# Exponent arguments of the first mLSTM tile of each batch made by TensorE in the score banks; the other three tiles keep the broadcast of M, in one 24 KB buffer

## The chip, the cores and the metric

The kernel runs on one core of a Trainium2 chip. The metric is the device time of one execution in microseconds (us), lower is better. The kernel before took 1408.21 us (median of three runs, 1406.31 to 1415.27). All engine work below is in fp32 unless a row says otherwise.

## The reference

Four layers follow each other, each added to x (4 batches x 512 tokens x 512 features): an mLSTM cross attention, a mixture of experts (16 experts, top 4, and a shared one), a sigmoid attention and a gated feed-forward. The change touches the first. Cut to what matters:

```python
ig = (x @ Wi + bi); fg = (x @ Wf + bf)          # per batch, head and token
log_f_cum = cumsum(log_sigmoid(fg))
log_D = where(ltr, log_f_cum_s - log_f_cum_t, -inf) + ig_t
max_log_D = max(log_D, axis=-1)
D = exp(log_D - max_log_D)
qk = einsum('bhsd,bhtd->bhst', qh, kh) / sqrt(dh)
C = qk * D
normalizer = maximum(abs(C.sum(-1)), exp(-max_log_D))
h = einsum('bhst,bhtd->bhsd', C / (normalizer + EPS), vh)
hn = (h - mean(h)) * rsqrt(var(h) + EPS) * ln_scale   # over the 32 features of a head
```

There are 16 heads of 32 features. With A_t = ig_t - log_f_cum_t and M_s = the running maximum of A up to s, the exponent of D is A_t - M_s, and D is zero for t > s.

## The kernel before

The kernel is one program in which each engine has its own instruction list, kept in step by semaphores. Its stages are closed by `stage_end`, at which all five engines wait for each other. Stage 0 (to 66.9 us of the profiled span) norms x, transposes it, and makes the gates: `Aq` (A) and `Mq` (M), heads on partitions and 512 tokens along the row, and `WQ`, `WK` and others from them. SyncE (its rows are SPq) issues the DMAs: `M_dram<-Mq` and `W_dram<-WQ` are written to memory, so that they can be read back as broadcasts.

Stage 1 (66.9 to 202.6 us) is the mLSTM. It runs over 16 tiles t of 128 queries, 4 tiles to a batch of 512 tokens; t // 4 is the batch b and t % 4 the chunk c within it. The part within a chunk uses a 128x128 matrix D per head; earlier chunks come in through a state of 32x32 per head. For each tile, in the order of its engine's list:

- SyncE loads `Mb` (M of 16 heads x 256 tokens, the same on all 128 partitions, 2 MB a transfer, two buffers, every second tile: L496), `cx` (the 128 context rows, L500), and once a batch `WQb` (four transfers, L505).
- Exponent arguments `Dm = A_t - M_s`: VectorE (DVE) for heads 0 to 8 (`exponents`, L1183), GpSimd (POOL) for heads 9 to 11 (`some_args`, L670), and ScalarE (ACT) makes exp and argument at once for heads 12 to 15 (`decays`, L851), then the exp of the first twelve (L856). POOL zeroes what is above the diagonal (`causal`, affine select, L677) and so releases `D_ready`.
- TensorE (PE): `state_of` (L1699), `earlier` (L1708, the state of earlier chunks), `turn_heads` of the tile before (L1728), `scores_of` the next tile (L1686), `within` (L1719, which reads Cm). The scores of 16 heads fill four PSUM banks, `BANK[i]` for heads i, i+4, i+8, i+12.
- DVE: `weights` (L1194), four SCALAR_TENSOR_TENSOR, one a bank, `Cm = scores * Dm`, each releases `C_ready`; `state_part` (L1204 or L1206 and L1207); `keep_heads` of the tile before (L1211, L1213); `exponents` two tiles ahead; `variance` (L1218).
- ACT: `squares` of the tile before (L873), `keep_hT` (L843), `spread_state` (L866), `decays` two tiles ahead.
- POOL: `some_args`, `weighted_k` (L654), `values` (L646), `scaled_q` (L662), `causal`.

`exponents(t + 2)` stands ahead of `weights(t + 1)` in DVE's list, so a late `Mb` for tile 2 holds up the weights of tile 1. `Dm` and `Cm` have two buffers each, by the parity of t. Below, W(t) is the start of `weights(t)`, the first row of L1194 for a tile.

Of the kernel before, what the change touches and what calls it, by code (L numbers as in the profile page):

```python
# [116 lines left out]
def build(nc, x, ctx, ctxT, Wi, bi, Wf, bf, ln_scale, router_wT, e_bias, gate_upT, downT,  # L117
          w_gateT, w_upT, w_downT, out):
    with ExitStack() as stack:
# [25 lines left out]
        M_dram = nc.dram_tensor("M_dram", (P, S), F32, kind="Internal").ap()  # L145
        W_dram = nc.dram_tensor("W_dram", (P, S), F32, kind="Internal").ap()
# [30 lines left out]
        Mb = a1b("Mb", [P, 2, NH, 2 * P])  # L177
        WQb = a1b("WQb", [P, NG, S])
# [284 lines left out]
        def _(sp):  # L463
# [14 lines left out]

            sp.wait_ge(aM_ready, 1)
# [8 lines left out]
            for t in range(NT):  # L488
                b, c, p = place(t)
                if c % 2 == 0:  # L490
                    m = t // 2 % 2
                    if t >= 4:
                        sp.wait_ge(dve_args, t - 2)
                        sp.wait_ge(pool_args, t - 2)
                        sp.wait_ge(act_decays, t - 2)
                    sp.dma_start(Mb[:, m], M_dram[b * 32:b * 32 + NH, c * P:(c + 2) * P].unsqueeze(0).to_broadcast([P, NH, 2 * P])).then_inc(Mb_loaded[m], 16)  # L496
                if t >= 2:
                    sp.wait_ge(w_ready, t - 1)
                    sp.wait_ge(kw_ready, states(t - 2) + 1 if (t - 2) % CPB < CPB - 1 else states(t - 2))
# [109 lines left out]
        def _(pool):  # L609
# [14 lines left out]
            stage_end(pool, 0)  # L624


            pool.memset(St[:, :, :, :], 0.0)
            pool.memset(w[:, :, :, :], 1.0)
            steps(pool.memset(turn[:, :, :], 0.0))
            for i in range(HPG):  # L630
# [6 lines left out]
                                         base=1 - DH, pattern=[[0, 1]], channel_multiplier=1))  # L637
            pool.sem_inc(consts_ready, 1)
# [25 lines left out]
            def some_args(t):  # L664
                b, c, p = place(t)
                pool.wait_ge(Mb_loaded[t // 2 % 2], 16 * (t // 4 + 1))
# [3 lines left out]
                pool.tensor_tensor(Dm[:, p, hs], bc(tk[:, 2, c, b * 32 + DH_END:b * 32 + PH_END], [P, PH_END - DH_END, P]),  # L670
                                   Mb[:, t // 2 % 2, hs, c % 2 * P:(c % 2 + 1) * P], ALU.subtract).then_inc(pool_args, 1)

            def causal(t):
                p = t % 2
                pool.wait_ge(act_decays, t + 1)
                pool.wait_ge(decays_made, t + 1)
                pool.affine_select(out=Dm[:, p], in_=Dm[:, p], compare_op=ALU.is_ge, fill=0.0,  # L677
                                   base=0, pattern=[[0, NH], [1, P]], channel_multiplier=-1).then_inc(D_ready, 1)

            for t in range(NT):  # L680
                some_args(t)
# [117 lines left out]
        def _(act):  # L799
# [38 lines left out]
            act.wait_ge(consts_ready, 2)  # L838

# [5 lines left out]
            def decays(t):  # L845
                b, c, p = place(t)
                act.wait_ge(Mb_loaded[t // 2 % 2], 16 * (t // 4 + 1))
                if t >= 2:
                    act.wait_ge(C_ready, HPG * (t - 1))
                for h in range(PH_END, NH):  # L850
                    ins = act.activation(Dm[:, p, h], Mb[:, t // 2 % 2, h, c % 2 * P:(c % 2 + 1) * P], ACT.Exp,  # L851
                                         bias=tk[:, 2, c, b * 32 + h:b * 32 + h + 1], scale=-1.0)
                ins.then_inc(act_decays, 1)
                act.wait_ge(dve_args, t + 1)
                act.wait_ge(pool_args, t + 1)
                act.activation(Dm[:, p, 0:PH_END], Dm[:, p, 0:PH_END], ACT.Exp).then_inc(decays_made, 1)  # L856

# [17 lines left out]
            for t in range(2):  # L875
                decays(t)
# [244 lines left out]
        def _(dve):  # L1121
# [55 lines left out]
            def exponents(t):  # L1177

                b, c, p = place(t)
                dve.wait_ge(Mb_loaded[t // 2 % 2], 16 * (t // 4 + 1))  # L1180
                if t >= 2:
                    dve.wait_ge(C_ready, HPG * (t - 1))
                dve.tensor_tensor(Dm[:, p, 0:DH_END], bc(tk[:, 2, c, b * 32:b * 32 + DH_END], [P, DH_END, P]),  # L1183
                                  Mb[:, t // 2 % 2, 0:DH_END, c % 2 * P:(c % 2 + 1) * P], ALU.subtract).then_inc(dve_args, 1)
# [35 lines left out]
            exponents(0)  # L1220
            exponents(1)
            for t in range(NT):
# [5 lines left out]
                if t + 2 < NT:  # L1228
# [400 lines left out]
        def _(pe):  # L1629
# [48 lines left out]

            def scores_of(t):
# [330 lines left out]
```

## Time and profile before

| | us |
|---|---|
| median of three runs | 1408.21 |
| the profiled execution, device time | 1411.6 |
| its span, first to last instruction | 1409.8 |
| stage 0 of it | 0 to 66.9 |
| stage 1 of it (mLSTM) | 66.9 to 202.6 |
| the rest (experts, sigmoid attention, feed-forward) | 202.6 to 1409.8 |

Busy over the span: PE 1217.3 us (86%), DVE 798.7 (57%), ACT 682.6 (48%), POOL 815.1 (58%). A row of a timeline gives the start, the duration in us, engine, line, operation, what it writes and reads, how many instructions were merged into the row, and in brackets how long the engine had been idle before it and what ended that. Rows that were merged overlap a little, so an engine's rows can sum to slightly more than the time.

### The profile page before, as it was taken

The numbers are of one execution on the slowest core, as the hardware profiler recorded it, in microseconds if no ns is written. First come the engines' busy times: TensorE is split into PE (matmuls) and PEld (weight loads), VectorE is DVE, ScalarE is ACT, GpSimd is POOL, SyncE is SP. The second block draws the span as 40 slices with busy tenths as digits, with TensorE's granted clock in tenths as the row PEclk, the third lists the DMA queues.
The fourth block names the chain that finished last, engine by engine and source line by source line (L and its number), as shares of the span: only waits on it lengthen the run. The fifth ranks groups of instructions, "written<-read, shape, count | busy, mean of one in ns | idle before, by whom it ended". The sixth has DMA issues, their size and how long they took to land. (4 is left out here: it accounts for less than half of the span.)

```text
span 1409.8 us, 21698 instructions
## 1 busy us (share of the span) xinstructions
PE 1217.3 (86%) x7384; PEld 1008.3 (72%) x7384; DVE 798.7 (57%) x1229; ACT 682.6 (48%) x1110; POOL 815.1 (58%) x467
## 2 busy tenths in 40 slices
PE   5446636977999999999982899999999999999999
PEld 2236526856788888888762687878878787878887
DVE  5469995596444444444446468554774578562223
ACT  1446636634676667667651443633353433532331
POOL 0089943125767767667634278637874678635562
PEclk9779976999999999999996999999999999999999
DMA  7188710322899999899975244126521453123221
GB/s 251 40 242 237 218 61 17 120 75 68 260 292 293 294 283 300 272 297 280 265 258 179 82 157 148 47 75 221 174 84 45 165 194 134 45 76 119 105 90 45
DMA packets 100867, 232.92 MB, mean 165 GB/s; under 512 B 14400, under 2 KB 30784, under 8 KB 100800
## 3 DMA queue, kind: packets, MB, share of 16 engines
q1 hardware_dynamic: 88160, 190.59, 41.6%
q0 software_dynamic: 12640, 41.43, 10.2%
q8 instruction: 43, 0.70, 0.2%
q14 instruction: 24, 0.20, 0.0%
HBM read 198.42 MB, written 33.55 MB: 165 GB/s over the span
## 5 line engine op out<-in xcount | busy, mean ns | idle before, releaser
L707 POOL TENSOR_TENSOR gu_lo<-gu_raw,gu_hi 128x1536 fp32r<-128x1536 f32 x49 | 171.0, 3491 | 114.0 <-ACT gu_hi L910 105.5
L761 POOL TENSOR_TENSOR wgu_lo<-wgu_raw,wgu_hi 128x2048 fp32r<-128x2048 f32 x31 | 143.7, 4635 | 140.8 <-ACT wgu_hi L1021 140.8
L1640 PE MATMUL pB<-gu_hi,x_hi 128*128 128x384 f32 x440 | 160.0, 364 | 3.1 <-POOL gu_lo L707 2.4
L1641 PE MATMUL pB<-gu_lo,x_hi 128*128 128x384 f32 x440 | 150.3, 342 | 0.0
L1642 PE MATMUL pB<-gu_hi,x_lo 128*128 128x384 f32 x440 | 150.2, 341 | 0.0
L1361 DVE TENSOR_TENSOR x_lo<-pA,x_hi 128x512 fp32r<-128x512 f32 x110 | 75.8, 690 | 128.5 <-ACT x_hi L922 128.4
L1549 DVE TENSOR_TENSOR fsg<-fsg,pB 128x512 f32<-128x512 f32 x64 | 42.7, 682 | 169.7 <-ACT fsg L1075 169.7
L1470 DVE SCALAR_TENSOR_TENSOR X<-G,ck,X 128x512 f32<-128x512 f32 x56 | 114.1, 2038 | 37.9 <-DMA G<-Ys,slot 36.5
L771 POOL TENSOR_TENSOR fh_lo<-fsg,fh_hi 128x512 fp32r<-128x512 f32 x64 | 84.6, 1344 | 74.0 <-ACT fh_hi L1080 73.9
L727 POOL DMA_INDIRECT xr<-Xt,rowtok x94 | 98.4, 1047 | 22.5 <-issue 17.5
L1640 PE MATMUL pA<-r_hi,wgu_hi 128*128 128x512 f32 x256 | 100.7, 394 | 8.7 <-DVE fsg L1549 5.8
L1075 ACT ACTIVATE fsg<-pA 128x512 f32<-128x512 f32 x64 | 37.8, 596 | 141.3 <-PE pB L1642 141.1
L1642 PE MATMUL pA<-r_hi,wgu_lo 128*128 128x512 f32 x256 | 100.1, 391 | 0.0
L1641 PE MATMUL pA<-r_lo,wgu_hi 128*128 128x512 f32 x256 | 100.1, 391 | 0.0
L1642 PE MATMUL pB<-r_hi,wgu_lo 128*128 128x512 f32 x256 | 99.6, 389 | 0.0
L1640 PE MATMUL pB<-r_hi,wgu_hi 128*128 128x512 f32 x256 | 99.6, 389 | 0.0
L1641 PE MATMUL pB<-r_lo,wgu_hi 128*128 128x512 f32 x256 | 99.6, 389 | 0.0
L922 ACT ACTIVATE x_hi<-pA 128x512 fp32r<-128x512 f32 x110 | 66.1, 602 | 67.9 <-PE pA L1788 67.6
L766 POOL TENSOR_TENSOR wdn_lo<-wdn_raw,wdn_hi 128x1024 fp32r<-128x1024 f32 x31 | 77.9, 2513 | 23.5 <-ACT wdn_hi L1028 23.5
L1640 PEld LDWEIGHTS pB<-gu_hi,x_hi 128*128 128x128 f32 x440 | 85.0, 193 | 5.5 <-POOL gu_lo L707 2.7
L944 ACT ACTIVATE yo<-pD 128x512 f32<-128x512 f32 x110 | 59.7, 595 | 55.9 <-PE pD L1819 55.8
L1641 PEld LDWEIGHTS pB<-gu_lo,x_hi 128*128 128x128 f32 x440 | 85.1, 193 | 0.0
(348 smaller groups left out, 3287.9 us busy)
## 6 DMA issues: line engine op xcount, KB each, us to landing
gu_raw<-gate_upT SPq DMA_DIRECT2D x49, 768.0 KB
Ys<-yo SPq DMA_DIRECT2D x94, 256.0 KB, 4.6
Mb<-M_dram SPq DMA_DIRECT2D x8, 2048.0 KB, 11.5
wgu_raw<-w_gateT SPq DMA_DIRECT2D x32, 512.0 KB, 3.6
wgu_raw<-w_upT SPq DMA_DIRECT2D x32, 512.0 KB, 4.5
wdn_raw<-w_downT SPq DMA_DIRECT2D x32, 512.0 KB, 3.9
dn_raw<-downT SPq DMA_DIRECT2D x98, 128.0 KB
dn_raw<-downT SPq DMA_DIRECT2D x49, 192.0 KB
```

The costliest lines, as they stand in the source:

```text
L707: pool.tensor_tensor(gu_lo[:, p], gu_raw[:, p], gu_hi[:, p].bitcast(F32), ALU.subtract).then_inc(gw_lo, 1)
L727: pool.indirect_dma_start(out=xr[:, p, q, :], out_offset=None, in_=Xt, in_offset=bass.IndirectOffsetOnAxis(ap=rowtok[:, r:r + 1], axis=0)) ...
L761: pool.tensor_tensor(wgu_lo[:, p], wgu_raw[:, p], wgu_hi[:, p].bitcast(F32), ALU.subtract).then_inc(wgu_lo_made, 1)
L766: pool.tensor_tensor(wdn_lo[:, p], wdn_raw[:, p], wdn_hi[:, p].bitcast(F32), ALU.subtract).then_inc(wdn_lo_made, 1)
L771: pool.tensor_tensor(fh_lo[:, v % 2, j], fsg[:, j], fh_hi[:, v % 2, j].bitcast(F32), ALU.subtract).then_inc(fh_lo_ready, 1)
L922: act.activation(flat(x_hi[:, q]), pA[:, q], ACT.Copy).then_inc(x_hi_e, 1)
L944: act.activation(yo[:, q], pD[:, q], ACT.Copy).then_inc(y_e, 1)
L1361: dve.tensor_tensor(flat(x_lo[:, q]), pA[:, q], flat(x_hi[:, q]).bitcast(F32), ALU.subtract).then_inc(x_lo_e, 1)
L1470: ins = dve.scalar_tensor_tensor(out=X[:, t, :], in0=g_rows(t, k), scalar=ck[:, t, k:k + 1], in1=X[:, t, :], op0=ALU.mult, op1=ALU.add)
L1640: pe.matmul(out_, ah, bh, start=c == 0, stop=False)
L1641: pe.matmul(out_, ah, bl, start=False, stop=False)
L1642: ins = pe.matmul(out_, al, bh, start=False, stop=c == n - 1)
```

## The change

Tiles 0, 4, 8 and 12 (chunk 0 of each batch) no longer use `Mb`. Their arguments are made by PE as a matmul with 5 rows: four rows hold A of four heads (against rows that are 1 for one head and 0 for the others), the fifth holds -1 against M. So four matmuls of 128x512 outputs, one per score bank, give the arguments of all 16 heads in the banks in which the scores of the same tile are put afterwards. ACT takes the exp out of each bank in one instruction, POOL selects each bank's heads in one instruction, and PE may put the scores into a bank once its exp is done.

`A_rows` and `M_rows` hold the operands for all batches. POOL sets their constants in stage 0 (one memset each, 128x512 and 128x2048, and four affine selects of 32x2048), where it also makes `St` and `turn` now; the memset of `w` stays in stage 1. SyncE writes `Aq` to memory too and loads the A and M rows in eight small DMAs. `Mb` is one buffer with chunks 1 to 3 of a batch, loaded in two parts: chunk 1 (1 MB, in pieces of 512 bytes) and chunks 2 and 3 (2 MB, pieces of 1 KB). For batch 0 the first part is issued at the end of stage 0. For later batches it is issued in the batch before (at c = 2), and the second part behind `WQb` at c = 0.

The core of the diff:

```diff
+            def load_Mb(b, part):
+                c, n = (1, 1) if part == 0 else (2, 2)
+                if b >= 1:
+                    done_ = from_Mb(CPB * (b - 1) + c + n - 1) + 1
...
+            sp.wait_ge(rows_ready, 1)
             sp.wait_ge(aM_ready, 1)
             sp.dma_start(M_dram, Mq[:, :]).then_inc(M_stored, 16)
+            sp.dma_start(A_dram, Aq[:, :]).then_inc(A_stored, 16)
+            sp.wait_ge(M_stored, 16)
+            load_M()
+            sp.wait_ge(A_stored, 16)
+            load_A()
             sp.wait_ge(exps_ready, 1)
             sp.dma_start(W_dram, WQ[:, :]).then_inc(W_stored, 16)
-            sp.wait_ge(M_stored, 16)
+            load_Mb(0, 0)
             sp.wait_ge(W_stored, 16)
             stage_end(sp, 0)
...
+            for t in range(2):
+                load_cx(t)
+            load_WQ(0)
+            load_Mb(0, 1)
...
             def causal(t):
                 p = t % 2
+                if t % CPB == 0:
+                    for i in range(HPG):
+                        pool.wait_ge(exps_made, HPG * (t // CPB) + i + 1)
+                        ins = pool.affine_select(out=Dm[:, p, i::HPG], in_=Dm[:, p, i::HPG], compare_op=ALU.is_ge, fill=0.0,
+                                                 base=0, pattern=[[0, NG], [1, P]], channel_multiplier=-1)
+                    ins.then_inc(D_ready, 1)
...
             for t in range(NT):
-                some_args(t)
+                if t % CPB > 0:
+                    some_args(t)
...
+            def first_decays(t):
+                p = t % 2
+                if t >= 2:
+                    act.wait_ge(C_ready, HPG * (t - 1))
+                for i in range(HPG):
+                    act.wait_ge(args_done, HPG * (t // CPB) + i + 1)
+                    act.activation(Dm[:, p, i::HPG], BANK[i].rearrange("p (j s) -> p j s", j=NG), ACT.Exp).then_inc(exps_made, 1)
...
                 if t >= 1:
                     squares(t - 1)
+                if (t + 1) % CPB == 0 and t + 1 < NT:
+                    first_decays(t + 1)
                 keep_hT(t)
...
-            exponents(0)
             exponents(1)
...
-                if t + 2 < NT:
+                if t + 2 < NT and (t + 2) % CPB > 0:
                     exponents(t + 2)
...
+            def args_of(t):
+                b, c, p = place(t)
+                for i in range(HPG):
+                    rows = slice(DH * i, DH * i + HPG + 1)
+                    if t >= 1:
+                        pe.wait_ge(C_ready, HPG * (t - 1) + i + 1)
+                    pe.matmul(BANK[i], A_rows[rows, b], M_rows[rows, b].rearrange("p j s -> p (j s)"), start=True, stop=True).then_inc(args_done, 1)
...
                 if t + 1 < NT:
-                    scores_of(t + 1)
-                within(t)
+                    if (t + 1) % CPB == 0:
+                        args_of(t + 1)
+                        within(t)
+                        scores_of(t + 1)
```

Where it moves instructions. First PE's list in iteration 3, around the end of batch 0 (pA and pC are the score banks, pD the head sums, pB the turned heads). Before, the scores of tile 4 stand ahead of `within(3)`:

```order
L1728 MATMUL pB<-turn,hTs 128x132 [waits hs_ready,hT_kept]
L1728 MATMUL pB<-turn,hTs 128x132 x3
L1686 MATMUL pA<-qT,ctxTb 128x128 [waits C_ready]
L1686 MATMUL pA<-qT,ctxTb 128x128
L1686 MATMUL pC<-qT,ctxTb 128x128 x2
...
L1719 MATMUL pD<-Cm,w 32x128 [waits C_ready,hT_kept,w_ready]
L1719 MATMUL pD<-Cm,w 32x128 x15
```

The same place in the changed kernel:

```order
L1813 MATMUL pB<-turn,hTs 128x132 [waits hs_ready,hT_kept]
L1813 MATMUL pB<-turn,hTs 128x132 x3
L1760 MATMUL pA<-M_rows,A_rows 128x512 [waits C_ready] x2
L1760 MATMUL pC<-M_rows,A_rows 128x512 [waits C_ready] x2
L1804 MATMUL pD<-Cm,w 32x128 [waits C_ready,hT_kept,w_ready]
L1804 MATMUL pD<-Cm,w 32x128 x15
L1771 MATMUL pA<-qT,ctxTb 128x128 [waits exps_made,C_ready]
L1771 MATMUL pA<-qT,ctxTb 128x128 [waits exps_made]
L1771 MATMUL pC<-qT,ctxTb 128x128 [waits exps_made] x2
```

The four argument matmuls stand behind `turn_heads(2)`, and the scores of tile 4 have moved behind `within(3)` and wait for ACT's four exps.

Second POOL's list at the same place, from tile 4's first instruction on, before:

```order
L670 TENSOR_TENSOR Dm<-tk,Mb 128x384 [waits C_ready,Mb_loaded0]
L654 TENSOR_TENSOR kw<-cx,tk 128x512 [waits st_done,cx_loaded0]
L646 TENSOR_TENSOR w<-cx 128x16x31 [waits intra_done,cx_loaded0]
L677 AFFINE_SELECT Dm<-Dm 128x2048 [waits decays_made,act_decays]
L670 TENSOR_TENSOR Dm<-tk,Mb 128x384 [waits C_ready,Mb_loaded0]
```

and in the changed kernel:

```order
L714 TENSOR_TENSOR kw<-cx,tk 128x512 [waits st_done,cx_loaded0]
L706 TENSOR_TENSOR w<-cx 128x16x31 [waits intra_done,cx_loaded0]
L738 AFFINE_SELECT Dm<-Dm 128x4x128 [waits exps_made] x4
L730 TENSOR_TENSOR Dm<-tk,Mb 128x384 [waits C_ready,Mb_loaded0]
```

The arguments of tile 4 are gone from POOL, and its one select is four, each behind an exp.

Third SyncE's list from the end of stage 0 to the last load of batch 0's M, before:

```order
L480 DMA M_dram<-Mq 128x512 [waits aM_ready]
L482 DMA W_dram<-WQ 128x512 [waits exps_ready]
L496 DMA Mb<-M_dram 128x16x256 [waits W_stored,M_stored,stage_done0]
L500 DMA cx<-ctx 128x512
L505 DMA WQb<-W_dram 32x4x512 x4
L500 DMA cx<-ctx 128x512
L496 DMA Mb<-M_dram 128x16x256
```

and in the changed kernel:

```order
L526 DMA M_dram<-Mq 128x512 [waits aM_ready,rows_ready]
L527 DMA A_dram<-Aq 128x512
L504 DMA M_rows<-M_dram 1x16x128 [waits M_stored]
L504 DMA M_rows<-M_dram 1x16x128 x3
L499 DMA A_rows<-A_dram 4x4x128 [waits A_stored]
L499 DMA A_rows<-A_dram 4x4x128 x3
L533 DMA W_dram<-WQ 128x512 [waits exps_ready]
L513 DMA Mb<-M_dram 128x16x128
L518 DMA cx<-ctx 128x512 [waits W_stored,stage_done0]
L518 DMA cx<-ctx 128x512
L522 DMA WQb<-W_dram 32x4x512 x4
L513 DMA Mb<-M_dram 128x16x256
```

Ten DMAs are new ahead of the stage's end (the copy of A, eight small loads and the first half-size part of `Mb`); behind it stand both `cx`, `WQb` and the 2 MB part.

## Rows read from the trace of the kernel before

**Rows 1.** Windows: PE, PEld, DVE, ACT, POOL busy (instructions), granted clock, DMA share, GB/s
```profile
160.00:180.00 20.00, 12.91 (x328) 11.43 (x328) 19.18 (x29) 13.17 (x30) 18.93 (x13) 1.00 0.64 179
110.00:112.00 2.00, 2.00 (x40) 1.74 (x40) 2.00 (x3) 0.00 (x0) 2.00 (x2) 0.50 1.09 349
```

**Rows 2.** Waits in stage 1: who waited for whom, total us, times, longest
```profile
DVE Dm L1183 <- DMA Mb<-M_dram: 17.8, 3, 14.1
```

**Rows 3.** Timeline of SyncE (issue of DMAs), end of stage 0 and batches 0 and 1
```profile
57.06 0.34 SPq L480 DMA_DIRECT2D M_dram<-Mq  x1
61.73 0.34 SPq L482 DMA_DIRECT2D W_dram<-WQ  x1
...
101.38 1.75 SPq L505 DMA_DIRECT2D WQb<-W_dram  x4
```

**Rows 4.** Timeline of DVE, batch 0
```profile
76.73 4.11 DVE L1183 TENSOR_TENSOR Dm<-tk,Mb 128x1152 f32<-128x1152 f32 x2 [14.11 <-DMA Mb<-M_dram]
...
89.99 1.36 DVE L1183 TENSOR_TENSOR Dm<-tk,Mb 128x1152 f32<-128x1152 f32 x1 [3.54 <-DMA Mb<-M_dram]
91.27 1.28 DVE L1194 SCALAR_TENSOR_TENSOR Cm<-pA,Dm 128x512 f32<-128x512 f32 x2
```

**Rows 5.** DMA issues: tile, queue, count, KB each, median us from issue to landing
```profile
wg<-Wi SPq DMA_DIRECT2D x1, 96.0 KB, 5.5
M_dram<-Mq SPq DMA_DIRECT2D x1, 256.0 KB, 2.0
```

**Rows 6.** The instructions of Mb: time from issue to landing
```profile
DMA to landing us min/median/max: 9.7/11.5/16.4
```

**Rows 7.** Timeline of POOL, the selects of tiles 0 and 1
```profile
81.67 2.00 POOL L677 TENSOR_SCALAR_AFFINE_SELECT Dm<-Dm 128x2048 f32<-128x2048 f32 x1
...
87.62 2.01 POOL L677 TENSOR_SCALAR_AFFINE_SELECT Dm<-Dm 128x2048 f32<-128x2048 f32 x1
```

**Rows 8.** The instructions of Dm: count, ns min/median/max, first and last start
```profile
L670 POOL TENSOR_TENSOR Dm<-tk,Mb x16: 822/1922/1992, 76.7 to 180.2; 128x384 f32<-128x384 f32 x16
L1183 DVE TENSOR_TENSOR Dm<-tk,Mb x16: 1358/2068/2924, 76.7 to 179.3; 128x1152 f32<-128x1152 f32 x16
```

**Rows 9.** Timeline of DVE: W(4), W(6), exponents, W(8), W(10)
```profile
112.04 1.27 DVE L1194 SCALAR_TENSOR_TENSOR Cm<-pA,Dm 128x512 f32<-128x512 f32 x2
...
127.51 1.27 DVE L1194 SCALAR_TENSOR_TENSOR Cm<-pA,Dm 128x512 f32<-128x512 f32 x2
...
132.91 1.98 DVE L1183 TENSOR_TENSOR Dm<-tk,Mb 128x1152 f32<-128x1152 f32 x1
...
140.57 1.27 DVE L1194 SCALAR_TENSOR_TENSOR Cm<-pA,Dm 128x512 f32<-128x512 f32 x2
...
154.74 1.27 DVE L1194 SCALAR_TENSOR_TENSOR Cm<-pA,Dm 128x512 f32<-128x512 f32 x2
```

**Rows 10.** Timeline of ACT and PE between W(6) and W(8)
```profile
130.03 0.38 PE L1686 MATMUL pA<-qT,ctxTb 32*128 32x128 f32 x2 [0.98 <-DVE Cm L1194]
...
131.14 1.08 PE L1719 MATMUL pD<-Cm,w 128*32 128x128 f32 x32
...
132.28 0.60 ACT L843 ACTIVATE hTs<-pD 128x512 f32<-128x512 f32 x1 [2.21 <-PE pD L1719]
...
134.13 1.13 PE L1708 MATMUL pD<-qs,St 128*128 128x128 f32 x8 [1.91 <-ACT St L866]
135.09 1.07 PE L1728 MATMUL pB<-turn,hTs 128*128 128x132 f32 x8
```

**Rows 11.** Timeline of PE in stage 0: four fp32 matmuls of 512 columns
```profile
44.51 3.65 PE L1667 MATMUL pD<-qT,wg 128*64 128x512 f32 x8
```

**Rows 12.** Timeline of ACT and DVE in stage 0, POOL at its end
```profile
65.94 0.89 ACT L835 ACTIVATE decP<-pC 32x64 f32<-32x64 f32 x4 [0.73 <-PE pC L1675]
...
66.92 0.52 POOL L627 MEMSET St<- 128x512 f32 x1 [62.81 <-ACTq L343]
...
11.97 0.43 DVE L1140 TENSOR_TENSOR wg<-wg 128x256 f32<-128x256 f32 x1 [11.97 <-DMA lnb<-ln_scale]
```

More of the change, by code:

```diff
@@ L176, in build @@
         a1b = Arena(nc, a1.at)
-        Mb = a1b("Mb", [P, 2, NH, 2 * P])
-        WQb = a1b("WQb", [P, NG, S])
         cx = a1b("cx", [P, 2, E])
@@ L192, in build @@
         rec = a1b("rec", [P, NT, NH])
+        a1c = Arena(nc, max(a1a.at, a1b.at))
+        Mb = a1c("Mb", [P, NH, (CPB - 1) * P])
+        A_rows = a1c("A_rows", [P, B, P])
+        M_rows = a1c("M_rows", [P, B, NG, P])
+        WQb = a1c("WQb", [P, NG, S])
+        St = a1c("St", [P, NG, HPG, DH])
+        turn = a1c("turn", [P, HPG, V1])
         a2 = Arena(nc, keep.at)
@@ new lines, in _ @@
+            for t in range(2):
+                load_cx(t)
+            load_WQ(0)
+            load_Mb(0, 1)
+            for t in range(2, NT):
+                b, c, p = place(t)
+                sp.wait_ge(w_ready, t - 1)
+                sp.wait_ge(kw_ready, states(t - 2) + 1 if (t - 2) % CPB < CPB - 1 else states(t - 2))
+                load_cx(t)
+                if c == 0:
+                    sp.wait_ge(qs_ready, (CPB - 1) * b)
+                    load_WQ(b)
+                if b + 1 < B and c == 2:
+                    load_Mb(b + 1, 0)
+                if b >= 1 and c == 0:
+                    load_Mb(b, 1)
@@ L623, in _ @@
             pool.sem_inc(consts_ready, 1)
-            stage_end(pool, 0)
+            pool.memset(A_rows[:, :, :], -1.0)
+            steps(pool.memset(M_rows[:, :, :, :], 0.0))
+            for i in range(HPG):
+                rows = M_rows[DH * i:DH * (i + 1)]
+                ins = pool.affine_select(out=rows, in_=rows, compare_op=ALU.not_equal, fill=1.0,
+                                         base=0, pattern=[[0, B], [-1, NG], [0, P]], channel_multiplier=1)
+                if i < HPG - 1:
+                    steps.tell(ins)
+                else:
+                    steps(ins)
+            pool.sem_inc(rows_ready, 1)
             pool.memset(St[:, :, :, :], 0.0)
-            pool.memset(w[:, :, :, :], 1.0)
             steps(pool.memset(turn[:, :, :], 0.0))
@@ L873, in squares @@
                 act.activation(sq[:, :, :].rearrange("p (j h) e -> p j h e", j=2), OUT[:, :, :, 0:DH], ACT.Square).then_inc(sq_ready, 1)
-            for t in range(2):
-                decays(t)
+            first_decays(0)
+            decays(1)
             for t in range(NT):
@@ L1227, in _ @@
                     keep_heads(t - 1)
-                if t + 2 < NT:
+                if t + 2 < NT and (t + 2) % CPB > 0:
                     exponents(t + 2)
@@ L1676, in _ @@
             stage_end(pe, 0)
+            def args_of(t):
+                b, c, p = place(t)
+                for i in range(HPG):
+                    rows = slice(DH * i, DH * i + HPG + 1)
+                    if t >= 1:
+                        pe.wait_ge(C_ready, HPG * (t - 1) + i + 1)
+                    pe.matmul(BANK[i], A_rows[rows, b], M_rows[rows, b].rearrange("p j s -> p (j s)"), start=True, stop=True).then_inc(args_done, 1)
             def scores_of(t):
```

84 lines of the change are left out of this document (51 added, 33 removed).

## The prediction

> **What bounds the kernel now.** I read the windows first, then the waits of stage 1, then the timelines of its engines. In the middle of the mLSTM stage DVE is busy 19.2 of 20 us and POOL 18.9, PE 12.9 and ACT 13.2 [rows 1]. The page's 86% for PE comes from the later stages, which the change does not touch. So within stage 1 the pair DVE and POOL sets the pace, and they hinder each other: the TENSOR_TENSOR of POOL that makes arguments takes 0.82 us at its shortest and 1.92 in the median, that of DVE 1.36 and 2.07 [rows 8]. The added time is about one instruction of the other engine, so I read it as "they take turns". Work of these two kinds therefore adds up.
>
> The other loss is at the start of the stage. DVE waits 17.8 us in all for `Mb`, 14.1 of them the longest [rows 2]. The 2 MB load of tiles 0 and 1 is issued only when stage 0 is closed, at 66.9 (ACT's last work ends at 66.8 [rows 12]), and lands 9.7 us later [rows 6], at 76.6, where DVE's wait ends [rows 4]. The chain of argument, exp and select then takes to the end of POOL's select at 83.7 [rows 7]. The second wait counts more. `exponents(2)` stands ahead of `weights(1)` and starts at 89.99 after an idle of 3.54 us for the second `Mb`, so W(1) is 91.27 [rows 4]. Between the two landings, 76.6 and 89.95, lie 13.35 us for 3.5 MB (cx 0.25, WQb 1, cx 0.25, Mb 2).
>
> **The change, term 1: the start of the stage.** SyncE has ten more DMAs ahead of the stage's end. M's copy is issued at 57.1 [rows 3] and lands 2.0 us later [rows 5], at about 59.1; with the copy of A issued behind it I take 59.3. Eight small loads at 0.44 us an issue (WQb: four in 1.75 [rows 3]) take it to 62.8; the W copy, issued at 61.73 before [rows 3], then goes at about 63.0, and the 1 MB part of Mb at 63.4. W is stored at about 65.2. ACT ends stage 0 at 66.8 [rows 12], so the later W copy is covered; that cover is 1.6 us thick, and beyond it every us is paid.
>
> No row has a packet of 512 bytes. The 2 MB `Mb` is 128 packets of 1 KB for each of 16 DMA engines, in 9.7 us of which 2.0 are the landing of any store [rows 5, 6]: 60 ns a packet. The 96 KB of `Wi` are 96 packets of 64 bytes an engine in 5.5 us: 36 ns [rows 5]. The 1 MB part has 128 packets an engine, so it lands 2.0 + 4.6 to 7.7 us after 63.4, at 70.0 to 73.1. I take the middle, 71.5, since 512 lies between the two sizes. The Trainium skill (DMA: Bandwidth & Descriptors, Specifications) gives 512 bytes as the smallest transfer at line rate; by that a packet of 512 would take half the time of one of 1 KB, the part would land at about 69.3, and the gain of this term would be 2 us more. No run here shows that yet.
>
> Behind it stand the same 3.5 MB as before, so the 2 MB part lands at 71.5 + 13.35 = 84.9, and W(1) is 1.3 us later (89.95 to 91.27 before), 86.2. That is **5.1 us earlier** (3.5 to 6.6). Tile 0's new path is shorter than that. cx lands at 72.5 (0.25 MB at the pace of the 3.5), kw and w are about 1 us each for POOL (its 5.95 us from select to select [rows 7] are that select, 2.00, arguments, 0.82, and three such instructions), so 74.6, and the exps of tile 0 are long done. Four selects of a quarter of 2.00 us each, with 0.05 more for each start, give 76.8. The five instructions of tile 1 end 6 us later, at 82.8, 3.4 us ahead of W(1). If the packets are slower than I assume, both move together.
>
> **Term 2: constants in stage 0.** POOL, idle for 62.8 us up to 66.9 [rows 12], now has from 4.1 on 2.4 us of memsets (512 columns take 0.52) and four selects of 2.0 us, which run from about 6.7 to 14.7. DVE's TENSOR_TENSOR on `wg` at 11.97 [rows 12] falls among them and, if the two take turns, waits 0.75 us. All of stage 0 hangs on DVE's first batch: **+0.8 us** (0 if it hides, 2.0 for a whole select).
>
> **Term 3: the last tile of a batch to the first of the next.** Take W(6) = 127.51 as zero; before, W(8) is at 13.06 [rows 9]. The removed work is `exponents(8)`, 1.98 us at 132.91 with its turn [rows 9], and 0.82 of POOL. DVE reaches W(7) at 5.9 instead of 7.9. But PE then has a chain. C(6) done 2.4, scores(7) to 3.6, within(6) to 4.8, hT kept, state spread, earlier(7) from 6.6, turn_heads(6) to 8.65 [rows 10]. Only then come the argument matmuls, as the order shows. C(7) was done at 8.4, so all four may start. One fp32 matmul of 512 columns is two instructions of 0.43 us (four in 3.65 [rows 11]), 0.86. The scores, on 32*128 tiles as these will be, show 32 instructions of 128 columns in 1.1 us [rows 10] where one after another they would take 3.4, so four banks run side by side: done at 9.6. ACT's squares(6) comes first and ends at 9.3; four exps of 128x512, 0.6 each like L843 [rows 10] and 0.5 apart, end at 10.25, 10.75, 11.25, 11.75. DVE has squares at 9.3, keep_heads to 10.2, and then `exponents(9)`, 1.36 us, which takes its turn against the selects: DVE to 11.55, four selects to 13.65. PE has within(7) to 10.7 and scores(8) from 11.8 to 12.95. So D is last, and W(8) = 13.7: **+0.65 us, three times, +2.0**. The bounds of one: 12.95 if selects and exponents do not take turns (-0.1), and 14.7 with PE at half clock (matmuls 1.7, within(7) and scores(8) 1.9 and 2.0): +1.6.
>
> **Term 4: the two tiles behind it.** W(8) to W(10) is 14.17 us before [rows 9]. After, POOL has lost its lead of some 1.7 us over DVE and does some_args(9), kw, w, qs, select with `exponents(10)` taking its turn inside. By the same prices: D(9) 7.35 after W(8), W(9) 7.4; D(10) at 14.65 and W(10) at 14.8. **+0.7 for batches 2 and 3, +1.4**. For batch 1 before shows 15.47 us (112.04 to 127.51 [rows 9]) because PE had the half clock at 110 to 112, 0.50 of full, 1.2 GHz [rows 1]; if it is full there after, that pair takes 14.9: -0.6. Together **+0.8** (-2 to +3).
>
> **Nothing** for the loads of batches 1 to 3: the 2 MB part goes behind WQb, as before, and 1 us sooner. If DVE waits for it, it costs what it is late. The 1 MB of `Mb` saved in each of them has no taker, as DVE's wait for `Mb` lies in batch 0: 14.1 and 3.5 of 17.8 us [rows 2, 4].
>
> **Sum:** -5.1 + 0.8 + 2.0 + 0.8 = -1.5 us. Against the profiled device time, 1411.6, that is 1410.1; this execution lies 3.4 above the median of the runs, and against 1408.21 it is **1406.7 us**.
>
> **Rivals.**
> A, forecast (0.45): the gain of the start is mostly given back at the batch ends. 1406.7, its own range 1403 to 1410.
> B (0.28): no give-back. Selects and exponents do not collide, or POOL and DVE use the 2.8 us of work removed per batch: terms 3 and 4 are -0.3 and -1.3. For it: the two are the bound, and less work is less time. Against it: the PE chain to 8.65 leaves both idle. 1408.2 - 5.1 + 0.8 - 1.6 = 1402.3.
> C, slower than before (0.14): the argument matmuls run one after another. Full clock: 3.4 us, exps end at 12.85, select at 14.0, scores at 14.4: +1.3 at each batch end instead of +0.65. At the half clock that the trace shows at the end of batch 0: 6.8, and W(4) some 5.7 later than in A. Sum -1.5 + 5.7 + 2 x 0.75 = +5.7, 1414. It decides when the batch ends cost over 1.2 us each. Against it: the scores run side by side.
> D (0.1): the change doesn't start the stage sooner. The small loads delay W's copy beyond 66.8, or the 512-byte packets take 60 ns and more, so that the 2 MB part lands where it did. 1408.2 + 0.8 + 2.8 - 2 = about 1410.
> The rest (0.03) is a shift of PE's clock in later stages.
>
> A change of 1% (14 us) is about what a measurement of this kernel tells from none. Only C at half clock in all batches (+15) or a start that gains twice what I see passes it: faster 0.03, same 0.94, slower 0.03. The range takes A, B, most of C and D: 1399 to 1414.
>
> **What will show it.** Term 1: the 1 MB part lands at 70 to 73 and W(1) at 86 (it was 91.3). Term 2: stage 0 closes at 67.7. Term 3: the four L1760 matmuls overlap and end about 1 us after turn_heads(6); W(6) to W(8) is 13.7, with the last select ending last. Term 4: W(8) to W(10) about 14.9. Stage 1 then ends about 1.5 us sooner. A W(1) beyond 89, a pair W(6) to W(8) under 12.5 or over 15, or L1760 rows one behind another would make the prediction wrong.

## The result: 0.9% slower, and the profile after

| | before | changed |
|---|---|---|
| median of the first comparison | 1410.93 (4 runs) | 1427.17 (4 runs) |
| ratio, 95% interval | | 1.0094 (1.0061 to 1.0126) |
| median of a second one, later | 1414.19 (23 runs) | 1425.38 (10 runs) |
| ratio, 95% interval | | 1.0075 (1.0046 to 1.0103) |
| span of the profiled execution | 1409.8 | 1424.0 |
| stage 0 ends | 66.9 | 67.1 |
| W(1) | 91.27 | 89.72 |
| W(15) | 187.97 | 195.93 |

The ratio is the one on record, with its interval; it is not the quotient of the two medians, which is 1.0115 for the first comparison and 1.0079 for the second. By the ratio the change costs 8.6 to 17.8 us in the first comparison and 6.5 to 14.6 in the second. Where the difference of two kernels' times is given in us below, it is one of medians unless the text says otherwise, and for the same two kernels it was 16.2 us in the first comparison and 11.2 in the second.

The forecast was 1406.7. W(1), where the gain was expected, came 1.55 us sooner and W(15) came 7.96 later, so the tiles between took 9.5 us more. The end of the stage adds 2.4, and the first store of Xt, which follows it, is issued at 269.97 against 259.53, +10.4. (From W(15) to that store it took 71.5 to 75.1 us in the thirteen traces of this study, so the 2.4 may be scatter.) From there to the first load of k_raw the code is the same in every kernel; it took 453.7 us before, 456.0 after, and 450.4 to 456.0 in all thirteen traces. The last 3.8 us of the 14.2 between the spans (2.3 there, 1.5 behind it) are therefore not explained by the change: they are of the size of this scatter. A part of the loss lies in no row at all: the device time exceeds the span by 1.8 us in the kernel before (1411.6 against 1409.8) and by 3.1 in the changed one (1427.1 against 1424.0). All versions of the changed kernel had 2.4 to 3.0 on average over their runs, the kernel before and its one variant 1.8; what it is spent on stays open.

The windows of the changed kernel (columns as in [rows 1]):

```profile
160.00:180.00 20.00, 17.25 (x272) 14.29 (x272) 14.73 (x25) 12.01 (x26) 12.55 (x12) 0.83 0.66 185
```

In [rows 1] DVE was busy 19.18 us and POOL 18.93 in this stretch. Now they are busy 14.73 and 12.55: the pair that set the pace stands idle. The waits of stage 1 say for what (who waited for whom, total us, times, longest):

```profile
DVE Cm L1270 <- issue: 19.5, 11, 4.6
...
POOL kw L714 <- DMA cx<-ctx: 18.4, 4, 7.2
DVE Dm L1259 <- DMA Mb<-M_dram: 17.2, 2, 11.9
...
POOL Dm L738 <- ACT Dm L930: 10.0, 3, 3.6
```

DVE's wait for `Mb` is hardly smaller than in [rows 2], and a wait of POOL for `cx` is new. The timeline of SyncE, from the end of stage 0 to batch 1, answers to [rows 3]:

```profile
64.12 0.43 SPq L513 DMA_DIRECT2D Mb<-M_dram  x1
67.17 0.91 SPq L518 DMA_DIRECT2D cx<-ctx  x2
68.12 4.59 SPq L522 DMA_DIRECT2D WQb<-W_dram  x4
72.75 0.53 SPq L513 DMA_DIRECT2D Mb<-M_dram  x1
...
99.86 1.76 SPq L522 DMA_DIRECT2D WQb<-W_dram  x4
101.72 0.38 SPq L513 DMA_DIRECT2D Mb<-M_dram  x1
102.20 6.58 SPq L518 DMA_DIRECT2D cx<-ctx  x2
```

The last two rows are the matter. cx of tile 5 is issued at 102.20, behind 1 MB of `WQb` and 2 MB of `Mb`. Here is the same place before:

```profile
101.38 1.75 SPq L505 DMA_DIRECT2D WQb<-W_dram  x4
103.23 0.38 SPq L500 DMA_DIRECT2D cx<-ctx  x1
103.71 0.49 SPq L496 DMA_DIRECT2D Mb<-M_dram  x1
```

It stood ahead of the 2 MB, because `Mb` of tile 6 was loaded in the turn of tile 6. The changed loop loads the second part of `Mb` in the turn of tile 4 (c = 0), and so ahead of cx of tiles 5, 9 and 13. POOL pays for it; its timeline after (tile 5, then tile 9):

```profile
110.51 0.82 POOL L730 TENSOR_TENSOR Dm<-tk,Mb 128x384 f32<-128x384 f32 x1
115.34 1.07 POOL L714 TENSOR_TENSOR kw<-cx,tk 128x512 f32<-128x512 f32 x1 [4.00 <-DMA cx<-ctx]
...
118.56 2.00 POOL L744 TENSOR_SCALAR_AFFINE_SELECT Dm<-Dm 128x2048 f32<-128x2048 f32 x1
...
146.16 1.54 POOL L714 TENSOR_TENSOR kw<-cx,tk 128x512 f32<-128x512 f32 x1 [3.73 <-DMA cx<-ctx]
```

cx lands 13.1 us after its issue. Behind the waiting `weighted_k(5)` stand `values`, `scaled_q` and the select of tile 5, and DVE's W(5) waits for that select. DVE's timeline answers to [rows 4] and [rows 9]:

```profile
74.76 1.36 DVE L1259 TENSOR_TENSOR Dm<-tk,Mb 128x1152 f32<-128x1152 f32 x1 [11.91 <-DMA Mb<-M_dram]
...
88.45 1.36 DVE L1259 TENSOR_TENSOR Dm<-tk,Mb 128x1152 f32<-128x1152 f32 x1 [5.32 <-DMA Mb<-M_dram]
89.72 1.28 DVE L1270 SCALAR_TENSOR_TENSOR Cm<-pA,Dm 128x512 f32<-128x512 f32 x2
...
110.63 1.29 DVE L1270 SCALAR_TENSOR_TENSOR Cm<-pA,Dm 128x512 f32<-128x512 f32 x2 [1.75 <-PE pC L1771]
...
120.65 1.29 DVE L1270 SCALAR_TENSOR_TENSOR Cm<-pA,Dm 128x512 f32<-128x512 f32 x2 [4.56 <-issue]
...
127.79 1.29 DVE L1270 SCALAR_TENSOR_TENSOR Cm<-pA,Dm 128x512 f32<-128x512 f32 x2 [1.36 <-issue]
```

W(4) to W(5), 8.37 us before, is 10.02. The bracket with "issue" names no releaser; that it is the select shows from POOL's rows above: the select of tile 5 ends at 120.56, and W(5) starts at 120.65. The first rows give the other miss: the 1 MB part, issued at 64.12, lands at 74.7, and the 2 MB behind it at 88.4.

### The profile page after: what moved, and what is told of

Its sections match the earlier page's. It is cut to its first block and busy times, and to the rows that moved or that the text cites. A ratio compares the mean times of both kernels' runs of the same rounds, so it can differ in the third digit from the quotient of the medians.

```text
span 1424.0 us, 21771 instructions
## 1 busy us (share of the span) xinstructions
PE 1239.7 (87%) x7416; PEld 1022.2 (72%) x7416; DVE 779.3 (55%) x1225; ACT 681.9 (48%) x1106; POOL 816.1 (57%) x481
```

## The experiments

I read two causes out of the traces, and each has its own runs: the queue order in batches 1 to 3 (theory Q), and the small pieces of the first load of `Mb` (theory K). Against Q stood the chain of arguments, exps, scores and selects at the start of a batch (E). All times of stage 1 below come from one profiled execution of each kernel and are sums of differences of W(t): "borders" is W(2) to W(4), W(6) to W(8) and W(10) to W(12) together, "pairs behind" W(4) to W(6), W(8) to W(10) and W(12) to W(14).

| kernel | W(1) | borders | pairs behind | W(15) | median | ratio to before |
|---|---|---|---|---|---|---|
| before | 91.27 | 39.17 | 43.82 | 187.97 | 1410.9 to 1414.2 | |
| changed | 89.72 | 42.17 | 51.83 | 195.93 | 1427.17 | 1.0094 (1.0061 to 1.0126) |
| changed, again | 88.79 | 43.61 | 50.55 | 197.04 | 1425.38 | 1.0075 (1.0046 to 1.0103) |
| cx between WQb and Mb | 90.26 | 45.43 | 42.31 | 190.21 | 1415.98 | 1.0005 (0.9985 to 1.0025) |
| cx ahead of WQb | 90.88 | 42.82 | 43.07 | 188.98 | 1415.05 | 1.0013 (0.9991 to 1.0036) |
| before, cx late | 92.30 | 39.73 | 53.97 | 198.72 | 1424.58 | 1.0064 (1.0040 to 1.0088) |
| whole Mb in batch 0 | 88.70 | 46.39 | 46.97 | 195.50 | 1422.99 | 1.0052 (1.0023 to 1.0082) |
| both repairs | 88.18 | 42.86 | 42.57 | 188.16 | 1416.11 | 1.0013 (0.9994 to 1.0031) |
| both, whole Mb in all | 88.34 | 53.10 | 44.32 | 199.40 | 1429.78 | 1.0110 (1.0084 to 1.0136) |
| early start | 84.40 | 42.65 | 42.59 | 181.77 | 1411.22 | 0.9991 (0.9974 to 1.0008) |
| early start, again | 83.50 | 42.91 | 43.01 | 182.53 | 1410.23 | 0.9976 (0.9958 to 0.9994) |

**The queue order restored.** In the changed kernel, cx of tiles 5, 9 and 13 is issued ahead of the 2 MB:

```diff
-            for t in range(2, NT):
+            def cx_when_free(t):
                 sp.wait_ge(w_ready, t - 1)
...
+            for t in range(2, NT):
+                if c != 1:
+                    cx_when_free(t)
                 if c == 0:
                     sp.wait_ge(qs_ready, (CPB - 1) * b)
                     load_WQ(b)
+                    cx_when_free(t + 1)
```

> The changed kernel with one difference, in SyncE's order of batches 1 to 3: the context tile of the batch's second mLSTM tile (cx of tiles 5, 9, 13) is issued behind the 1 MB WQb and ahead of the 2 MB part of Mb, as in the kernel before; in the changed kernel it stands behind both. Theory Q (queue): in the changed kernel POOL waits 4.00, 3.73 and 3.40 us for that cx, and the stretches W(4)-W(6), W(8)-W(10), W(12)-W(14) took 17.16, 17.35 and 17.32 us against 15.47, 14.17 and 14.18 before. With the order restored the three waits fall below 1 us and the stretches to about 14.5 to 15, so stage 1 gets 6 to 9 us back, and the time falls from 1427 to 1418 to 1421. Rival E (the chain of argument matmuls, exponentials, scores and selects at the start of a batch costs it, and the wait for cx only stands where another wait would): POOL's waits go, but the stretches stay within 0.7 us of 17.3 and the time within 2 us of 1427. The stretches that end a batch, W(6)-W(8) and W(10)-W(12), at 13.94 and 14.52, stay as they are in both.

Measured: 1415.98, 11.2 us below the changed kernel's 1427.17 in the first comparison, 9.4 below its 1425.38 in the second, and not to be told from the kernel before. No wait of POOL for cx is left behind tile 0 (POOL's waits for cx in stage 1, columns as above):

```profile
POOL kw L719 <- DMA cx<-ctx: 7.6, 1, 7.6
```

The pairs behind took 14.40, 13.66 and 14.25 us where they had taken 17.16, 17.35 and 17.32: 9.5 us less. The gain in time is at or above the upper end of the 6 to 9 expected. What did not go as expected are the borders, 15.68 and 16.05 for the first two in place of 13.7 and 13.9; the next section takes that up. E falls.

**The same, cx ahead of WQb too:**

```diff
                 if c == 0:
+                    cx_when_free(t + 1)
                     sp.wait_ge(qs_ready, (CPB - 1) * b)
                     load_WQ(b)
-                    cx_when_free(t + 1)
```

> As the run with cx ahead of the 2 MB part of Mb, but cx of tiles 5, 9 and 13 goes ahead of the 1 MB WQb too, right behind cx of tiles 4, 8 and 12. Theory Q: the wait for cx goes altogether, and since WQb is first read by the scaled queries of the new batch's first tile, later than cx is, the time is the same as or up to 1.5 us below that of the run with cx between WQb and Mb. Rival E: 1425 to 1429. What would speak against this order: WQb lands 1 to 2 us later and POOL waits for it, then the time is up to 3 us above the other order's.

Measured: 1415.05, the same within the intervals. POOL does not wait for `WQb`. So 1 MB ahead of cx is harmless and 3 MB are not.

**The converse in the kernel before.** Only SyncE's order is touched, and there are no argument matmuls in it:

```diff
-                if c % 2 == 0:
...
-                    sp.dma_start(Mb[:, m], ...)
+                if c == 0 or t == 2:
+                    load_pair(t)
+                if b >= 1 and c == 1:
+                    load_pair(t + 1)
                 if t >= 2:
...
                 sp.dma_start(cx[:, p], ...)
```

> The kernel before with one difference, the converse of the first run: in batches 1 to 3 the second 2 MB broadcast of M (Mb of tiles 6, 10, 14) is issued ahead of cx of tiles 5, 9, 13, and so cx waits behind WQb and 2 MB, as in the changed kernel. Nothing of the argument matmuls is in it. Theory Q: POOL waits 3 to 4 us for cx three times, the stretches W(4)-W(6), W(8)-W(10), W(12)-W(14) grow from 15.47, 14.17, 14.18 by 1.5 to 3.2 us each, and the time goes from 1411 to 1416 to 1420. Rival E: within 2 us of 1411.

Measured: 1424.58 against 1412.93 on the same chip, +11.7 us by the medians and +9.0 (5.7 to 12.4) by the ratio: at or above the upper end of the +5 to +9 of theory Q. POOL waited 4.97, 5.12 and 4.49 us for cx, where 3 to 4 had been expected. Its timeline at tile 5:

```profile
118.21 1.56 POOL L660 TENSOR_TENSOR kw<-cx,tk 128x512 f32<-128x512 f32 x1 [4.97 <-DMA cx<-ctx]
```

The pairs behind grew by 10.15 us and the borders by 0.56. With the two runs above this closes a square. By the ratios, the order alone costs 0.64%, the rest of the change alone 0.13% (cx ahead of WQb), and both together 0.75% (second comparison) to 0.94% (first). By the medians it is 11.7 us, 2.1, and 11.2 to 16.2.

**Batch 0's Mb in one load**, 3 MB in pieces of 1.5 KB, where the 1 MB part stood:

```diff
-            load_Mb(0, 0)
+            sp.dma_start(Mb[:, :, :], M_dram[0:NH, P:CPB * P].unsqueeze(0).to_broadcast([P, NH, (CPB - 1) * P])).then_inc(Mb_loaded[0], 16)
...
             load_WQ(0)
-            load_Mb(0, 1)
```

> The changed kernel with one difference, in batch 0: Mb's three tiles (3 MB, pieces of 1.5 KB) are loaded by one DMA at the place of the 1 MB part, and the 2 MB part at the start of stage 1 is gone. In the changed kernel the 1 MB part of 512-byte pieces took 10.5 us from issue to landing, and the 2 MB of 1 KB pieces about as long, both 2048 pieces on 16 engines. Theory K (a piece costs about as much whether it is 512 bytes or 1 KB): the whole load of 2048 pieces takes 11 to 14 us and lands at 75 to 78, tile 1 starts no later than now, tile 2 no longer waits for Mb at 88.4, and W(1) comes at 87 to 89 against 89.72, W(2) up to 2 us sooner: 0 to 3 us off the time, 1424 to 1427. Rival B (the bytes pass at one rate, 2 MB in about 9.7 us): 3 MB take 14.5 us or more, land at 79 or later, W(0), W(1) move later by 1 to 3 us and the time rises to 1428 to 1431. Neither says anything of the waits for cx in batches 1 to 3, which stay.

Measured: 1422.99. Two answers about the DMA issues, of this run and of the changed kernel (tile, queue, count, KB each, median us from issue to landing; the second median holds the parts of batch 0 and of batch 1):

```profile
Mb<-M_dram SPq DMA_DIRECT2D x1, 3072.0 KB, 11.3
```

```profile
Mb<-M_dram SPq DMA_DIRECT2D x2, 1024.0 KB, 10.9
```

Three times the bytes take 0.4 us more. The other traces agree, from the issue to DVE's first instruction on `Mb` (ACT's in one of them): 10.6 to 11.4 us in five traces with the 1 MB part, 11.2 to 12.7 in six with the 3 MB at the same place. With the 2.0 us of any landing [rows 5] taken off, the 128 packets of an engine took 66 ns each at 512 bytes (10.5 us in batch 0), 60 at 1 KB (9.7 [rows 6]) and 73 at 1.5 KB (11.3). K holds. The Trainium skill (DMA: Bandwidth & Descriptors, Specifications) puts line rate at 512 bytes and above; the trace disagrees for this broadcast, whose 512-byte pieces ran at less than half the rate of its 1.5 KB pieces. W(1) came at 88.70 as expected, W(2) at 96.35. The time is 4.2 us below the first measurement of the changed kernel and 2.4 below the second, for 0 to 3 expected, and the intervals overlap. What was not expected is that POOL's waits for cx shrank to 2.52, 1.77 and 2.37 us, with nothing changed in those batches, perhaps because the borders ran longer (46.39) and covered part of them; PE had the half clock for 6.8 to 8.3 us of each of the three.

**The changed kernel again**, beside the next two:

> The changed kernel itself, unaltered, beside the two next runs on one chip. Every theory: about 1427, 1.0 to 1.3% above the kernel before. Its profile shows what repeats from one execution to the next: the three waits of POOL for cx (4.00, 3.73 and 3.40 us) within 0.7 us if they come from the order of the queue; the stretches in which PE has half its clock may fall elsewhere. The way from the first store of Xt to the first load of k_raw, where the code is the same in all kernels, took 453.7 us before and 456.0 after: if the 2.3 us are scatter it comes out between 450 and 456 again.

Measured: 1425.38, Xt to k_raw 453.0. At tiles 5 and 13 POOL waits 3.56 and 2.62 us for cx, at tile 9 4.05, which the profile puts down to a matmul of PE and not to cx. The three lie 0.4, 0.8 and 0.3 us from those of the first trace, for up to 0.7 expected, so the size roughly repeats; the releaser of that one at tile 9 stays open.

**Both repairs.** The whole load in batch 0 and cx ahead of WQb:

> The two partial repairs together: cx of tiles 5, 9 and 13 right behind cx of tiles 4, 8 and 12, ahead of WQb and Mb (alone: 1415.1), and batch 0's Mb in one DMA of 3 MB (alone: 1423.0, against 1427.2 of the changed kernel). Theory that the two are separate, the one at the start of stage 1 and the other at the batches' borders: no wait for cx, W(1) at about 88.7 and the time 1411 to 1415, within 0.3% of the kernel before. Rival (the whole load only helped by putting less in the queue ahead of tile 4, which the order of cx does already): 1414 to 1418, no better than the order alone.

Measured: W(1) 88.18, 1416.11, ratio 1.0013 (0.9994 to 1.0031). Expectation and rival overlap here, and the time does not tell them apart: the 2.7 us at W(1) against the kernel with cx ahead of WQb do not show in the medians.

**Whole loads in all batches**, issued behind cx of a batch's last tile:

```diff
-                if b + 1 < B and c == 2:
-                    load_Mb(b + 1, 0)
-                if b >= 1 and c == 0:
-                    load_Mb(b, 1)
+                if b + 1 < B and c == 3:
+                    load_Mb(b + 1)
```

> As the run with both repairs, and batches 1 to 3 load Mb whole too: one DMA of 3 MB in pieces of 1.5 KB, issued behind cx of the batch's last tile but after that tile's exponents, in place of 1 MB in pieces of 512 bytes and 2 MB in pieces of 1 KB. 2048 pieces a batch in place of 4096. Theory K (a piece costs about the same, 512 bytes to 1.5 KB): the 3 MB land 11 to 13 us after their issue at 97 to 98, near 110, up to 2 us after exponents of tile 5 run now (107 to 109), and WQb and cx land sooner, so the time is within 3 us of the run with both repairs, 1409 to 1417. Rival (the earlier small part was needed: exponents of tiles 5, 9, 13 stand ahead of W(4), W(8), W(12) on DVE and wait for 3 MB): DVE waits 2 to 4 us for Mb three times and the time is 1417 to 1424.

Measured: 1429.78, the slowest of all. The reason is neither of those named. DVE waits only 1.96, 0.94 and 1.30 us for `Mb` at tiles 5, 9 and 13, but now cx of tiles 4, 8 and 12 stands behind 3 MB, and POOL waits 9.59, 7.49 and 9.25 us for it. POOL's timeline:

```profile
98.31 2.00 POOL L744 TENSOR_SCALAR_AFFINE_SELECT Dm<-Dm 128x2048 f32<-128x2048 f32 x1
109.91 1.05 POOL L714 TENSOR_TENSOR kw<-cx,tk 128x512 f32<-128x512 f32 x1 [9.59 <-DMA cx<-ctx]
```

That is theory Q once more, and I had walked into it a second time: the loss has moved from the pairs behind (44.32) to the borders (53.10), with the place of the late cx. The Trainium skill (DMA: Bandwidth & Descriptors, Queues, rings and completion order) says that each DMA engine consumes the descriptors of a ring in ring order; by these rows, the trace agrees, since a 0.25 MB transfer that lands in 6.4 us in the median of the kernel before lands when the megabytes ahead of it have passed.

**Early start.** Both repairs, and cx of tiles 0 and 1 in a place of its own, loaded in stage 0. POOL selects tile 0 before anything that waits for `Mb`, and DVE does `weights(0)` ahead of `exponents(1)`:

```diff
+            for t in range(2):
+                load_cx(t)
             sp.wait_ge(rows_ready, 1)
...
-                if t % CPB > 0:
+                if t % CPB > 0 and t != 1:
                     some_args(t)
                 weighted_k(t)
                 values(t)
+                if t == 1:
+                    some_args(t)
...
-            exponents(1)
             for t in range(NT):
                 weights(t)
+                if t == 0:
+                    exponents(1)
```

> The run with both repairs, and the start of stage 1 in another order. cx of tiles 0 and 1 gets a place of its own and is loaded during stage 0, in place of behind Mb (POOL waited 8.47 us for it until 76.5); on POOL the selects of tile 0, whose exponentials are made by 70.4, come before anything that waits for Mb, and the values of tile 1 ahead of its arguments; DVE does the weights of tile 0, W(0), ahead of the exponents of tile 1 that wait for Mb until 75.4. Theory S (the start is worth what its chain is shorter): W(0) at 73 to 74 against 81.1, W(1) at 81 to 83 against 88.2, since then Mb (75.4), exponentials (1.5) and select (3.1) of tile 1 follow one another; W(2) likewise 5 to 7 us sooner, and the time 1408 to 1412, below the kernel before by 0.1 to 0.4%. Rival (WQb of 1 MB behind 3 MB of Mb, or the half clock of PE, takes over as the bound at the start): W(1) at 86 or later and the time 1412 to 1417.

Measured: W(0) 72.74, W(1) 84.40, 1411.22 against 1413.02. W(1) came 1.4 us later than the latest that I had expected. POOL's timeline shows why; `scaled_q(1)` stood in front of the select and waited for `WQb`:

```profile
81.07 1.26 POOL L728 TENSOR_TENSOR qs<-qT,WQb 128x512 f32<-128x512 f32 x1 [2.47 <-DMA WQb<-W_dram]
82.29 2.00 POOL L750 TENSOR_SCALAR_AFFINE_SELECT Dm<-Dm 128x2048 f32<-128x2048 f32 x1
```

The same start, but with `load_Mb(0, 0)` and, behind `load_WQ(0)`, `load_Mb(0, 1)` back in their places:

> The same start, but Mb of batch 0 in the two parts of the changed kernel (1 MB in pieces of 512 bytes ahead of WQb, 2 MB behind it) and only the order of cx repaired. Theory K (a piece costs about the same): the 1 MB lands at about 74 as the 3 MB do, so W(0) and W(1) as in the run with the whole load, and the 2 MB land at 87 to 88, where DVE's exponents of tile 2 would now wait for them 3 to 5 us: W(2) 2 to 4 us later than with the whole load and the time 2 to 4 us higher, 1411 to 1415. Rival B (the bytes count): the 1 MB lands at 71 to 72, W(1) comes 2 us sooner than with the whole load, and the time is no higher.

Measured: 1414.18, ratio 1.0011 (0.9994 to 1.0028). The 1 MB landed 10.9 us after its issue, at 75.4, as slow as before though no cx shared the queue with it; DVE then waited 9.0 us for the 2 MB until 86.7, and W(2) came at 95.18 against 91.52. K again, with one miss: W(1) was expected as early as with the whole load and came at 87.98 against 84.40, since `exponents(2)`, which waits for the 2 MB, stands ahead of `weights(1)`.

The select of tile 1 ahead of its scaled queries, and the early start measured again:

```diff
                 if t == 1:
                     some_args(t)
+                    causal(t)
                 scaled_q(t)
-                causal(t)
+                if t != 1:
+                    causal(t)
```

> The run with the early start, and on POOL the select of tile 1 ahead of the scaled queries of tile 1, which waited for WQb until 81.07 while the exponentials of tile 1 ended at 80.2. The select can start at 80.2 in place of 82.3, so W(1) comes at 82.3 to 83.5 in place of 84.4. Theory S (each microsecond at the start moves the end): 0.5 to 2 us below the run with the early start in its next measurement, 1409 to 1411. Rival (PE waits for the scaled queries next, so that W(2) does not move): W(1) sooner, W(2) at 91.5 as before, and no difference in the time.

> The run with the early start once more, to narrow its interval (median 1411.2, ratio 0.9991, interval 0.9974 to 1.0008). If its gain over the kernel before is real, the ratio is again below 1 and the two together lie below 1; its profiled execution had PE at half clock for less time than any other, and W(4)-W(15) at 76.55 us, so the next profile should come out longer than 1400.7 by 3 to 12 us. W(1) at 84 to 85 again.

Measured: 1410.36 with the select first, ratio 0.9979 (0.9958 to 0.9999), and 1410.23 for the early start, 0.9976 (0.9958 to 0.9994), both against 1413.57. W(1) moved to 81.60, W(2) only from 90.61 to 90.45: the select first brings nothing further, as its rival had it, though W(2) came sooner than the 91.5 named there. The early start, with the select first or without it, is the only version here that lies below the kernel before: by 1.8 us in one comparison, whose interval holds 1, and by 3.3 us in the other. Against that, W(15) came 5.4 to 6.2 us sooner in its two traces than in the kernel before. Its better profile, 1400.7, did not repeat (1408.4), as had been expected; W(1) was 83.50 there, for 84 to 85 expected.

## Why the prediction was wrong, step by step

**The step that failed** is "Nothing for the loads of batches 1 to 3: the 2 MB part goes behind WQb, as before, and 1 us sooner." I asked only whether somebody waits for the part that is moved, and not what is behind it now. It moved past cx of tiles 5, 9 and 13, in a queue that had a small transfer with a near deadline in it. The pairs behind the borders took 8.0 us more than before, and W(4) to W(6), W(8) to W(10), W(12) to W(14) alone tell the difference between the changed kernel and the one with cx ahead of WQb: 51.83 against 43.07, 8.8 us. The chances had no rival of this kind; "slower by over 1%" stood at 0.03. The measured 0.9%, with an interval of 0.6 to 1.3, is at that border, so 0.03 was too little: SyncE's lists of the later batches had not been set side by side.

**Term 1, -5.1: too large.** W(1) moved by -1.55. It scatters itself: the four kernels with the same work up to there (changed, changed again and the two with only cx moved) had it at 89.72, 88.79, 90.26 and 90.88, so the start gained 0.4 to 2.5 us against the one trace of the kernel before. The part was issued at 64.1 (predicted 63.4) and needed 10.5 us, not 8.1: the packet of 512 bytes cost 66 ns, outside the 36 to 60 that I had bounded it with. The 3.5 MB behind it took 13.7 us (13.35). That was the condition of rival D, "take 60 ns and more", and its start came in large part.

**Term 2, +0.8: right on the engine, hidden at the end.** DVE's instruction on `wg` took 1.10 us in place of 0.43 [rows 12], +0.67, but stage 0 ended only 0.2 later.

**Term 3, +0.65 a border: right with PE at full clock, too small where it is not.** W(2) to W(4) was 13.71 in the changed kernel, for a forecast of 13.7, and the argument matmuls did run side by side, as the forecast had it (timeline of PE, changed kernel):

```profile
105.51 0.70 PE L1760 MATMUL pA<-M_rows,A_rows 5*128 5x512 f32 x2
105.53 0.70 PE L1760 MATMUL pC<-M_rows,A_rows 5*128 5x512 f32 x2
106.05 0.59 PE L1760 MATMUL pA<-M_rows,A_rows 5*128 5x512 f32 x2
106.06 0.59 PE L1760 MATMUL pC<-M_rows,A_rows 5*128 5x512 f32 x2
```

So rival C's condition did not come. The selects were last, as forecast: they ended at 110.5 and W(4) came at 110.63, though the bracket in DVE's row names PE. Other borders took longer. In the kernel with cx between WQb and Mb, W(6) to W(8) took 16.05 us, and in the one with cx ahead of WQb 13.86. The windows of the first (columns as in [rows 1]), then those of the second:

```profile
134.00:136.00 2.00, 1.85 (x12) 1.88 (x13) 2.00 (x4) 0.06 (x1) 0.00 (x0) 0.73 1.03 207
136.00:138.00 2.00, 2.00 (x10) 1.47 (x13) 0.08 (x2) 0.60 (x1) 0.00 (x0) 0.50 1.05 290
```

```profile
134.00:136.00 2.00, 2.00 (x19) 1.30 (x17) 1.15 (x4) 0.60 (x1) 0.00 (x0) 1.00 1.06 206
136.00:138.00 2.00, 1.99 (x41) 1.42 (x37) 2.00 (x4) 1.67 (x4) 0.99 (x1) 1.00 1.08 266
```

The granted clock is 0.50, 1.2 GHz, in the one and full, 2.4 GHz, in the other, and DVE and POOL stand idle in the one: they wait for PE's chain. The kernel before had the half clock in its first border too, and W(2) to W(4) was 13.05 all the same (its windows):

```profile
106.00:108.00 2.00, 2.00 (x13) 2.00 (x12) 2.00 (x4) 2.00 (x4) 1.23 (x1) 0.59 1.05 214
108.00:110.00 2.00, 1.32 (x14) 1.01 (x15) 1.96 (x5) 0.77 (x2) 1.69 (x1) 0.50 1.05 276
```

There DVE is full in both rows and hides it. The change put PE into the chain of a border, and since then a half clock is paid for, by up to 2.3 us a border. In the kernels with cx early, borders that had the full clock but for at most their last 3 us took 13.7 to 14.5 us, and those with the half clock for longer 15.2 to 16.1. What sends the clock down at one border and not at the next was not found: the kernel before and the order run on it have low stretches too, without a single argument matmul.

**Term 4, +0.8: wrong sign once the queue is out of the way.** In the kernel with cx ahead of WQb the pairs took 43.07 us against 43.82, and 42.3 to 42.6 in two others. I had POOL's work meeting DVE's exponents again; the rows of the changed kernel that answer to [rows 8] show that this collision is mostly gone. In the kernel with cx ahead of WQb the medians are alike, 1387 and 828 ns.

```profile
L1259 DVE TENSOR_TENSOR Dm<-tk,Mb x12: 1348/1358/2083, 74.8 to 187.5; 128x1152 f32<-128x1152 f32 x12
L730 POOL TENSOR_TENSOR Dm<-tk,Mb x12: 817/822/1993, 80.3 to 190.8; 128x384 f32<-128x384 f32 x12
```

Terms 3 and 4 together were +2.8, and borders and pairs of the kernel with cx ahead of WQb give +3.65 - 0.75 = +2.9: right as a sum, with two errors that offset each other.

So without the move in the queue this change is what the forecast called it in kind, a small gain at the start that the borders give back. It comes out 0.1% slower (interval from -0.1% to +0.4%), not 0.1% faster. Of these 1.8 us, 0.9 lie outside the span of the instructions (2.7 us in place of 1.8), which no term of the sum had.

## What to carry to other kernels

When a large transfer is moved in a queue, list what it overtakes and how soon each of those is needed; a small load behind it lands when the large one has passed. A broadcast into many partitions was priced here by its pieces more than by its bytes (512 bytes to 1.5 KB), so splitting off a small part for an early start can win nothing. Work that is moved to an engine which was off the path brings that engine's bad stretches onto the path.

## What the runs showed of the hardware that I had not expected

The price of a broadcast's packet hardly depended on its size between 512 bytes and 1.5 KB: 66, 60 and 73 ns. A move of 2 MB by one place in SyncE's queue, three times in a kernel of 1410 us, cost 0.64% (0.40 to 0.88), 9 to 12 us, with no more bytes and no other instruction.
